# Loading each context chunk in two transfers, over 112 and 13 partitions, and the bias of keys and values over 128

### What does this kernel compute?

```python
kv = (cond @ Wkv + bkv).reshape(1, -1, 2, H, hd)   # cond: (8, 1500, 256)
k, v = (kv[:, :, 0], kv[:, :, 1])
k = _fq_sym(k, axis=-1)      # per key and head: rounded to 127 steps of its own maximum
v = _fq_sym(v, axis=2)       # per column: one scale over all 12,000 keys
attn = jnp.einsum('bhqd,bhkd->bhqk', q, k)
attn = jax.nn.softmax(attn.astype(jnp.float32), axis=-1)
attn = _fq_unsigned(attn, axis=-1)
out = jnp.einsum('bhqk,bhkd->bhqd', attn, v)
...
x = x + jnp.tanh(g_xattn[0]) * _L0_xattn_ref(_layernorm(x, axis=-1), ctx_2048, ...)
x = x + jnp.tanh(g_ffn[0]) * _L0_ffn_ref(_layernorm(x, axis=-1), ...)
x = x + jnp.tanh(g_xattn[1]) * _L1_xattn_ref(_layernorm(x, axis=-1), mask_BxSx4224_bf0, ctx_2048, ctx_2048, ...)
x = x + jnp.tanh(g_ffn[1]) * _L1_ffn_ref(_layernorm(x, axis=-1), ...)
```

### What does the change do?

A chunk is loaded by two transfers, the first over partitions 0 to 111, the second over partitions 112 to 124. Both raise the chunk's semaphore by 16, so TensorE and ScalarE wait for 32 where they waited for 16. The tile of the bias has 128 partitions instead of 125, and its load fills all of them; VectorE and GpSimd read the same partitions of it as before.

```diff
+LOAD_PARTS = (slice(0, 112), slice(112, KT))
...
-        bkv_bc = tensor(whole, "bkv_bc", [KT, 2 * D], F32)
+        bkv_bc = tensor(whole, "bkv_bc", [128, 2 * D], F32)
...
         def load_chunk(sp, n):
-            sp.dma_start(ctx_in[n % 2],
-                         ctx_rows[n * CH:(n + 1) * CH, :].rearrange("(p j) d -> p j d", p=KT)).then_inc(ctx_loaded[n % 2], 16)
+            rows = ctx_rows[n * CH:(n + 1) * CH, :].rearrange("(p j) d -> p j d", p=KT)
+            for p in LOAD_PARTS:
+                sp.dma_start(ctx_in[n % 2][p], rows[p]).then_inc(ctx_loaded[n % 2], 16)
...
-                    pe.wait_ge(ctx_loaded[b], 16 * (r + 1))
+                    pe.wait_ge(ctx_loaded[b], 32 * (r + 1))
...
-                act.dma_start(bkv_bc[:, :], bkv.partition_broadcast(KT)).then_inc(wkv_loaded, 16)
-                act.wait_ge(ctx_loaded[0], 16)
+                act.dma_start(bkv_bc[:, :], bkv.partition_broadcast(128)).then_inc(wkv_loaded, 16)
+                act.wait_ge(ctx_loaded[0], 32)
...
-                    nc.gpsimd.tensor_tensor(v, v, bkv_bc[:, D:2 * D].unsqueeze(1).to_broadcast([KT, KPC, D]), ALU.add) \
+                    nc.gpsimd.tensor_tensor(v, v, bkv_bc[0:KT, D:2 * D].unsqueeze(1).to_broadcast([KT, KPC, D]), ALU.add) \
```

### What did one profiled run look like?

One profiled execution on the slowest core, in us unless ns is written; L12 is line 12 of the kernel. 1 busy time (PEld: TensorE's weight loads), 2 busy tenths in 40 slices (PEclk: granted clock), 3 DMA queues, 4 the chain that ended last, 5 costly groups with the idle time before them and its releaser, 6 DMA issues. The chain is left out here.

```text
span 1277.9 us, 30924 instructions
## 1 busy us (share of the span) xinstructions
PE 1163.6 (91%) x10066; PEld 699.7 (55%) x10066; DVE 1120.4 (88%) x1974; ACT 943.1 (74%) x1527; POOL 895.0 (70%) x803
## 2 busy tenths in 40 slices
PE   5999999619999999999999999999999999868985
PEld 4888888502555555555555555555555555444552
DVE  3778888889999999999999999999999999564446
ACT  2344444343999999999999999999999999921113
POOL 1255545562899999999999889999988888830100
PEclk9999999855999999999999999999999999989997
DMA  4355555456776766766776776677777765679830
GB/s 154 120 190 205 191 202 187 132 122 185 135 140 113 140 138 123 139 143 128 134 140 130 129 142 138 124 142 141 120 141 142 119 113 107 120 198 279 246 73 15
DMA packets 418881, 184.65 MB, mean 144 GB/s; under 512 B 376291, under 2 KB 406011, under 8 KB 418792
## 3 DMA queue, kind: packets, MB, share of 16 engines
q1 hardware_dynamic: 394950, 151.66, 55.3%
q10 hardware_dynamic: 20386, 19.59, 4.6%
q0 software_dynamic: 3456, 12.29, 3.9%
HBM read 63.04 MB, written 32.35 MB: 75 GB/s over the span
## 5 line engine op out<-in xcount | busy, mean ns | idle before, releaser
L944 DVE TENSOR_REDUCE mx<-m_ps 128x500 f32 (+1 forms) x1344 | 800.9, 687 | 5.0 <-PE m_ps L848 4.8
L924 ACT ACTIVATE probs<-x_ps,nbias,sq_tile 128x1000 uint8<-128x1000 f32 x672 | 786.0, 1197 | 25.5 <-PE x_ps L856 13.9
L828 POOL CAST probsT<-words 125x1024 bf16<-125x1024 uint8 x672 | 673.7, 1041 | 92.7 <-PE o_ps L868 47.6
L848 PE MATMUL m_ps<-keys,q_stat 128*128 128x500 bf16 x1344 | 489.1, 382 | 30.3 <-PEq L673 23.3
L856 PE MATMUL x_ps<-keys,q_stat 128*128 128x500 bf16 x1344 | 400.3, 379 | 17.9 <-ACT probs L924 11.2
L868 PEld LDWEIGHTS o_ps<-v_int,probsT 125*128 125x128 bf16 x5376 | 294.0, 96 | 199.2 <-POOL probsT L828 5.1
L868 PE MATMUL o_ps<-v_int,probsT 125*128 125x32 bf16 x5376 | 321.1, 177 | 4.7 <-POOL probsT L828 4.6
L848 PEld LDWEIGHTS m_ps<-keys,q_stat 128*128 (+1 forms) x1344 | 130.4, 97 | 175.6 <-DVE mx L944 85.7
L391 PE MATMUL kv_ps<-wkv,v_int 128*125 128x256 f32 x768 | 181.8, 380 | 0.0
L391 PEld LDWEIGHTS kv_ps<-wkv,v_int 128*125 128x125 f32 x768 | 135.6, 189 | 23.2 <-issue 0.2
L924 ACT ACTIVATION_READ_ACCUMULATOR probs<-x_ps,nbias,sq_tile (+1 forms) x672 | 142.7, 212 | 0.0
(11 more groups left out here) (228 smaller groups left out, 801.0 us busy)
## 6 DMA issues: line engine op xcount, KB each, us to landing
kT_split<-v_int ACTq DMA_DIRECT2D x72, 250.0 KB, 3.2
keys<-kT_split SPq DMA_DIRECT2D x240, 75.0 KB, 2.6
v_int<-in_ctx SPq DMA_DIRECT2D x24, 500.0 KB
ctxT<-v_int SPq DMA_DIRECT2D x24, 500.0 KB, 4.3
v_int<-ctxT SPq DMA_DIRECT2D x4, 1500.0 KB, 8.0
keys<-ctxT SPq DMA_DIRECT2D x4, 1500.0 KB, 16.0
v_int<-in_ctx POOLq DMA_DIRECT2D x12, 500.0 KB, 12.9
words<-probs SPq DMA_TRANSPOSE x336, 3.3
```

Of the source, the lines that this page charges most:

```text
L828: m = nc.gpsimd.tensor_copy(probsT[0:KT, u % RING, r, :, :], pairs[:, :, :, r])
L848: pe.matmul(m_ps[:, k % MB, 0:CH], q_flat[:, bass.ds(n * 128, 128)], keys[pair % 2][:, k * CH:(k + 1) * CH], start=True, stop=True).then_i ...
L924: nc.scalar.activation(probs[:, at:at + len(ks) * CH // BLK, 0:BLK].rearrange("p (a b) c -> p a b c", a=len(ks)), x_ps[:, k % XB:k % XB + ...
L944: nc.vector.tensor_reduce(mx[:, bass.ds(in_pair(n, pair), 1), k], m_ps[:, k % MB, 0:CH], AX_X, ALU.max).then_inc(max_ready, 1)
```

### How fast was the old version?

| | |
|---|---|
| time, median of 3 runs | 1278.23 us (1277.74 to 1278.89) |
| the profiled execution | 1279.67 us, span 1277.9 us |
| mean granted TensorE clock | 0.962 |
| busy share: TensorE, VectorE, ScalarE, GpSimd | 91%, 88%, 74%, 70% |
| context chunk loads `v_int<-in_ctx` on SyncE's queue | 24, 500 KB each |
| `bkv_bc<-in_L_xattn_bkv` on ScalarE's queue | 1, 250 KB |

### What happened to the run time?

The edit hardly moved the run time (-0.44%).

| | before | after |
|---|---|---|
| time, median of 6 runs | 1278.49 us (1277.46 to 1279.48) | 1272.70 us (1272.36 to 1273.59) |
| ratio | | 0.9956, 95% interval 0.9943 to 0.9969 |
| the profiled execution | 1279.67 us, span 1277.9 us | 1272.57 us, span 1270.8 us |
| mean granted TensorE clock | 0.962 | 0.965 |

The account below looks back on a forecast made before the run. TensorE was taken to bound the context projection, with context loads bounding only its start. An earlier chunk 1 takes 6 us off: 1278.2 - 6 = 1272.2 us, range 1269.5 to 1275.2 us.

Parts of the forecast that it names:

- the five engines: First context loads: DMA share 0.33 at 125 GB/s, so about five of sixteen engines carry a chunk's 125 partitions.
- When chunk 1 lands: Start of the context projection: first five loads, 2.26 MB at 251 GB/s, bring chunk 1 at about 11 to 11.5 us.
- later chunks, landing sooner: Context projection behind the start: TensorE is full there, so later chunks landing sooner are worth nothing.
- The bias: Start of the projection: bias lands near 8.5 us instead of 12.5, is prepared by about 11.5 us, and stops nothing.
- The strongest case on the other side: Context projection: loads collide with stores, TensorE gaps of some 0.4 us in each of 24 chunks, 1282 us; slower: chance 0.03.
- the lead is carried unchanged through all that follows: From the projection's start onward: the 6 us shift passes through the full TensorE stage and all that follows.
- the sum: Whole kernel: 1278.2 us less the 6 us gone from the start gives 1272.2 us.

### Why was the prediction right?

The kernel before took 1278.49 us; 1272.2 us was predicted, and 1272.70 us was measured.

- **The main cause: the first loads of the context and the bias went over five DMA engines and now go over sixteen, so the second chunk (chunk 1), which the first projection waits for, was turned at 11.76 us instead of 17.57, and all that follows starts earlier.** The prediction read the five engines from the DMA share of 0.33 at 125 GB/s between 8 and 10 us. It took only one chunk to be moving then, which is a misreading: chunk 0 was turned at 9.60 us, the bias had landed at 12.5 us and chunk 1 was turned at 17.57 us, and all three had been issued by 2 us. The conclusion stands, and more strongly: three loads of 125 partitions from two queues were under way and together kept no more than five engines' worth busy, so they shared the same five. Cutting the chunks at partition 115 instead of 112, with the same two transfers, left the share at 0.31, the rate at 122 GB/s and the first projection at 18.12 us, and the kernel took 1276.30 us. What is left of the gain there, 2.0 us against the kernel before, is near the 1.4 us of the bias load alone. 112 is 16 x 7, and 115 is 5 x 23. The Trainium skill (DMA: Bandwidth & Descriptors, section Why a DMA increments its semaphore by 16 and not by 1) gives the rule: the number of engines is the largest one up to 16 that divides the slowest dimension of both sides. By that rule 125 and 115 partitions get five engines and 112 and 128 get sixteen, and the traces agree, with a DMA share of 0.31 to 0.33 against 0.94 to 1.05.
- **When chunk 1 lands.** Predicted: 11 to 11.5 us, from 2.26 MB at 251 GB/s. It was turned at 11.76 us, and the first projection started at 13.45 us instead of 19.26, a lead of 5.81 us; 6 was predicted. That the size came out so close is in part luck, as two errors offset each other. The engines moved faster, 278 GB/s from 2 to 6 us, 281 from 6 to 8 and 295 from 8 to 10, which is 2.26 MB by 10 us. But other loads shared the engines with chunk 1 to its end: Wq, issued at 6.98 us, for which the prediction allowed half a microsecond, and both transfers of chunk 2, issued by 9.8 us.
- **The gain is made by two chunks alone.** It was said that later chunks, landing sooner, are worth nothing. With only chunks 0 and 1 in two transfers the kernel took 1272.31 us, all of the gain; with all chunks but these two it took 1277.87 us, a ratio of 1.0002. TensorE is busy for 60.00 of 60.00 us from 60 to 120 us, and each chunk takes 9.07 us before and after.
- **The bias isn't what the projection waited for.** It was said to land near 8.5 us and not to hold anything up; it landed at 7.9. With the bias load alone changed to 128 partitions the kernel took 1276.93 us against 1278.29, which is 1.4 us with an interval that reaches to no gain. In its trace the bias landed 2.2 us sooner, but the projection started only 1.2 us sooner, together with chunk 1. The explanation, that the five engines that also carried chunk 1 had less to do, fits the estimate of 1.4 us (34 KB less for each at 25 GB/s). The rest, about 4.4 us, is left to the chunks in two transfers; they weren't measured without the change of the bias.
- **Loads against stores.** The strongest case on the other side was that loads over sixteen engines would hold up the stores of the split keys, with gaps on TensorE. There are none: TensorE is busy for 60.00 of 60.00 us from 60 to 120 us. GpSimd's wait for those stores, 7.6 us before, is gone from the waits after, and a store lands in 2.7 us instead of 3.3 (medians from 60 to 180 us).
- **The step that was too simple: that the lead is carried unchanged through all that follows.** In the traces 1.68 of the 5.9 us were lost again behind chunk 1, when the granted clock of the changed kernel fell after 2.26 us without work on TensorE, an idle time that is there before the change too; 1.70 us came back near 1160 us, where the clock fell in the execution before and not in the one after. With the idle time filled with unused matmuls in both kernels, neither trace shows the fall, the lead at chunk 2 is 5.65 us (53.17 against 47.52 us), and the times differ by 5.45 us. With the cut at partition 115, too, the first projection started 1.14 us sooner than before (18.12 against 19.26 us) and chunk 0's VectorE step only 0.2 us sooner, as TensorE's first projection matmuls were slow for longer there: two groups of four took 1.91 us each, where before only the first was that slow and later groups take 1.03 us. The medians of six runs each still differ by 5.79 us, close to the lead at the start, while the two traced spans differ by 7.1 us. That fits losses that come and go from one execution to the next and even out in the medians; with one trace of each kernel it is argued and not shown, and in so far the sum came out by luck.

What stays open: whether the idle time is what brings the fall, as one execution of each filled kernel was traced; what the filled idle time is worth in time, as its five runs lie between 1270.1 and 1273.2 us; and why chunk 1 was turned 0.9 us later with the later chunks in two transfers than with the bias change alone, of which 0.2 us were there before any load differed.

### What carries over to other kernels?

A DMA share near 5/16 while a load is being waited for is a load on few engines: look at its partition count, and cut the load so that the larger part is a multiple of 16. Look also at what else is on its way then, as loads of other queues can sit on the same few engines. The cut is worth doing where the load is waited for, which here were 2 of 24 chunks, and the gain is read as the shift of the first step that waited. To size a small change, compare the start of the same step at several places in both traces, and check the granted clock wherever the distance between them changes: one execution's total can be off by more than a small effect. With the bias load alone changed, the traced execution took 1278.28 us and the median was 1276.93.

### What did the runs show of the hardware?

- A transfer of 115 or 125 partitions moved at 122 to 125 GB/s on 0.31 to 0.33 of the sixteen engines, near 25 GB/s for each of five; the first loads of the changed kernel moved at 278 to 295 GB/s. The load of x, over 112 partitions both times, took 11.6 us from its issue to landing beside the first transfers of 125 partitions and 7.7 us in the changed kernel; that fits a wait behind them on the engines that they share, which was not tested alone.
- The same idle time of 2.26 us on TensorE was followed by a fall of the clock to 1.2 GHz in four of the six executions traced with it (the changed kernel, only the first two chunks, all but the first two, the bias alone) and by none in two (the kernel before, the cut at 115). Where it came, the distance from chunk 1 to chunk 2 was 12.74 us each time, and otherwise 11.06 or 11.07 us. The Trainium skill (TensorE: Matmul & The Clock Gate, section Part 1: The HAM clock gate (the "warmup" mystery)) says that what watches the engine's activity runs free and isn't restarted with the kernel. That agrees with a fall that comes in some executions and not in others; no run here shows what sets it.
